# The exponentials of an octet as one ScalarE instruction over four PSUM banks

### What is the reference?

```python
# first block: cross-attention to 77 context tokens
scores = jnp.einsum('bqhd,bkhd->bhqk', q, k) / jnp.sqrt(jnp.float32(dh))
attn = jax.nn.softmax(scores, axis=-1)
out = jnp.einsum('bhqk,bkhd->bqhd', attn, v).reshape(B, Lq, H)
# second block: self-attention, then cross-attention with a mask of the keys
s = jnp.einsum('bqhd,bkhd->bhqk', q, k) * scale
s = jnp.where(mask, s, jnp.finfo(s.dtype).min)
a = jax.nn.softmax(s, axis=-1)
return jnp.einsum('bhqk,bkhd->bqhd', a, v)
```

### What was edited?

The loop over two pairs of banks is gone: one instruction now takes all four banks, 2048 elements in each partition in place of twice 1024, and counts two on `exp_done` when it ends. Nothing else differs.

```diff
-                for pair in range(2):
-                    nc.scalar.activation(weights_e[0:self.keys, o % 2, 2 * pair:2 * pair + 2]
-                                         .rearrange("p i s q -> p (i s q)"),
-                                         ps[0:self.keys, 2 * pair:2 * pair + 2, :].rearrange("p i s -> p (i s)"),
-                                         ACT.Exp, bias=key_bias[0:LC, self.b:self.b + 1] if self.layer else 0.0,
-                                         scale=SCALE).then_inc(exp_done.sem, 1)
+                nc.scalar.activation(weights_e[0:self.keys, o % 2].rearrange("p i s q -> p (i s q)"),
+                                     ps[0:self.keys, 0:GROUPS, :].rearrange("p i s -> p (i s)"), ACT.Exp,
+                                     bias=key_bias[0:LC, self.b:self.b + 1] if self.layer else 0.0,
+                                     scale=SCALE).then_inc(exp_done.sem, 2)
```

### Where does the old version spend its time?

How to read it: one execution, slowest core, us unless ns; L and a number is a source line. 1 busy time by engine, 2 the same in 40 slices (tenths; PEclk the granted TensorE clock), 3 DMA queues, 4 the chain that set the end, 5 groups by cost and what they waited for, 6 DMA issues and landing times.

```text
span 980.7 us, 18800 instructions
## 1 busy us (share of the span) xinstructions
PE 892.6 (91%) x7939; PEld 531.4 (54%) x7940; DVE 583.5 (59%) x1216; ACT 419.1 (43%) x523; POOL 146.1 (15%) x267
## 2 busy tenths in 40 slices
PE   7799999787988899999989999999998999988976
PEld 5466555444554455655654556655654556646635
DVE  5657686747767774565785864567645766650110
ACT  2323332223442454376235684376324684471220
POOL 3311111111111021011130210011200101010010
PEclk7979999999999999999999999999999999999989
DMA  8520000000000000000010000000000000000000
GB/s 287 195 85 2 1 2 2 1 1 2 1 2 2 1 1 1 23 22 2 1 44 2 1 2 1 22 2 1 1 23 1 1 2 1 23 1 22 1 22 25
DMA packets 15388, 20.35 MB, mean 21 GB/s; under 512 B 856, under 2 KB 13378, under 8 KB 15298
## 3 DMA queue, kind: packets, MB, share of 16 engines
q1 hardware_dynamic: 15199, 19.05, 5.9%
q10 hardware_dynamic: 99, 0.03, 0.0%
HBM read 14.88 MB, written 4.19 MB: 19 GB/s over the span
## 4 chain that ended last, share of the span: by engine, by line
PE 75%; DVE 12%; ACT 6%; issue 2%; POOL 0%; DVEq 0%; ACTq 0%
PE ps L1822 12%; PE ps L1801 10%; PE ps L1122 9%; PE ps L1065 8%; PE ps L1213 8%; PE ps L1349 8%; PE ps L1157 8%; DVE neg_max L1080 5%; ACT arena L1138 4%; PE ps L1060 3%; PE ps L1126 2%; PE ps L1318 2%; PE ps L1116 2%; DVE tile_max L1260 1%; DVE arena L1287 1%
## 5 line engine op out<-in xcount | busy, mean ns | idle before, releaser
L1080 DVE TENSOR_REDUCE neg_max<-ps 128x16 f32<-128x1232 f32 (+1 forms) x96 | 165.2, 1722 | 94.9 <-PE ps L1065 94.3
L1138 ACT ACTIVATE arena<-ps 77x1024 f32<-77x1024 f32 (+1 forms) x128 | 123.8, 1018 | 183.9 <-PE ps L1126 183.7
L1167 DVE STREAM_TRANSPOSE arena<-ps 128x512 f32<-128x512 f32 x96 | 68.4, 712 | 107.9 <-PE ps L1157 107.7
L1801 PE MATMUL ps<-arena,w 128*128 128x512 f32 x256 | 123.9, 617 | 7.8 <-ACT arena L1329 7.5
L1822 PE MATMUL ps<-w_gated,arena 128*128 128x256 f32 x512 | 115.7, 382 | 5.0 <-ACT arena L1807 5.0
L1822 PEld LDWEIGHTS ps<-w_gated,arena 128*128 128x128 f32 x512 | 95.7, 190 | 25.1 <-issue 11.1
L1138 ACT ACTIVATE arena<-ps,key_bias 77x1024 f32<-77x1024 f32 x64 | 67.5, 1104 | 80.4 <-PE ps L1126 80.3
L1122 PE MATMUL ps<-arena,k_ctx_all 32*77 32x256 f32 x1024 | 82.3, 408 | 12.1 <-DVE neg_max L1080 11.6
L1329 ACT ACTIVATE arena<-ps,affine 128x512 f32<-128x512 f32 x64 | 46.2, 774 | 91.1 <-PE ps L1318 81.1
L1801 PEld LDWEIGHTS ps<-arena,w 128*128 128x128 f32 x256 | 46.5, 195 | 56.9 <-issue 49.3
L1830 DVE TENSOR_TENSOR arena<-arena,ps 128x256 f32<-128x256 f32 x32 | 13.5, 421 | 104.5 <-PE ps L1822 101.6
(11 more groups left out here) (158 smaller groups left out, 1250.8 us busy)
## 6 DMA issues: line engine op xcount, KB each, us to landing
out<-arena SPq DMA_DIRECT2D x8, 512.0 KB, 2.9
arena<-in_x SPq DMA_DIRECT2D x4, 512.0 KB, 4.0
arena<-in_x SPq DMA_DIRECT2D x2, 1024.0 KB, 7.2
w<-in_mlp_W SPq DMA_DIRECT2D x2, 1024.0 KB, 10.9
w_gated<-in_adaLN_W SPq DMA_DIRECT2D x1, 1536.0 KB, 12.1
arena<-in_mask SPq DMA_DIRECT2D x1, 1024.0 KB, 11.0
arena<-in_adaLN_W SPq DMA_DIRECT2D x1, 768.0 KB, 13.0
w_qkv<-in_qkv_W SPq DMA_DIRECT2D x1, 768.0 KB, 7.8
```

What stands on the lines that cost most here:

```text
L1080: nc.vector.tensor_reduce(peaks[:, self.n % 2, h, :, :, 2 * m:2 * m + 2], ps[:, bank:bank + GROUPS, 0:4 * self.keys].rearrange("p i (t s k ...
L1138: nc.scalar.activation(weights_e[0:self.keys, o % 2, 2 * pair:2 * pair + 2] .rearrange("p i s q -> p (i s q)"), ps[0:self.keys, 2 * pair:2 ...
L1167: nc.vector.transpose(out_t[:, o % 2], ps[:, 4, :]).then_inc(out_read.sem, 1)
L1801: last = nc.tensor.matmul(bank_of(self.unit), w_1[:, c, self.f * P:(self.f + 1) * P], xT_mlp[:, c, :], start=(c == 0), stop=(c == C - 1))
```

### What were the times without the change?

| What | Before |
|---|---|
| median of 3 runs | 984.06 us (978.62 to 984.52) |
| profiled execution, its own time | 983.02 us |
| span in the profile | 980.7 us |
| mean granted TensorE clock | 0.967 |
| TensorE matmuls busy | 892.6 us (91%) |
| VectorE busy | 583.5 us (59%) |
| ScalarE busy | 419.1 us (43%) |
| GpSimd busy | 146.1 us (15%) |
| chain that ended last: TensorE, VectorE, ScalarE | 75%, 12%, 6% |

### What happened to the run time?

The edit cost 1.6% of the run time.

The changed kernel takes 998.45 us (median of 4 runs, 995.52 to 998.93) against 983.57 us (median of 4) before, about 15 us slower. The ratio is 1.0156, with a 95% interval of 1.0129 to 1.0184.

What follows compares the result with a forecast made beforehand. TensorE was taken to bound the kernel. Savings of 4.5 + 5.4 = 10 us if every octet were exposed, about 5 us with half, cut to 3.3 us for VectorE waits, took 984.06 us to 980.8 us, range 975.5 to 985.5 us.

Steps and rivals of the forecast that it cites:

- That TensorE is the bound, and that the exponentials matter where it waits for them: TensorE matmuls busy 91% of the span; weight loads waited for the exponentials 49 times, 42.7 us, about half of 96 octets.
- The length of the one instruction: ScalarE's exponential over 2048 elements: about 1.86 us against 1.93 us for the pair; with the bias 1.94 against 2.11 us.
- terms of 1.10 and 0.83 us: Parts of the long exponential's estimated length with the bias, summed there to 1.94 us; saving 0.17 us on 32 octets.
- No collision follows from it, as the order on every engine stays: Claim that instruction order on every engine is unchanged, so no collision follows; given no time.
- It only makes the pair shorter: ScalarE's two exponentials per octet: no wait removed, pair shortened by less than one instruction's fixed cost, since the two overlap.
- The named way to a slower kernel: Long four-bank instruction 0.2 us above the pair adds 10 us on 49 exposed octets: 994 us; slower by over 1%: 0.04.
- A saving near 3.3 us: Whole kernel: about 5 us with half the octets exposed, less some turned into waits for VectorE's reductions, leaves 3.3 us.

### Why was the prediction wrong?

The forecast was 980.8 us, 3.3 us faster, from two overlapping exponentials becoming one. Measured were 998.45 us against 983.57 us. The main cause is that 35 loads of ScalarE's function table, 1.283 us each, which had run, in part or whole, while ScalarE waited for the scores, now come after that wait: with them drawn ahead of it again, and all else as changed, the kernel took 985.88 us.

**That TensorE is the bound, and that the exponentials matter where it waits for them, held.** TensorE's weight loads waited 42.7 us for them before and 61.1 us after, and all of the increase stands at the 35 octets with a table load. It is not the loss one for one: of the 15.8 us between the profiled spans, 5.8 us came ahead of the first of these octets, most of it where the granted clock was lower, and the lag grew by 11.2 us from there to the last exponentials.

**The length of the one instruction held.** It was put at 1.86 us, and 1.94 us with the bias. The trace shows 1.875 and 1.964 us, in place of pairs of 1.93 and 2.11 us. (The forecast's terms of 1.10 and 0.83 us give 1.93, not 1.94; nothing hangs on it.)

**The step that failed is "No collision follows from it, as the order on every engine stays", together with "It only makes the pair shorter".** The order on ScalarE did not stay, and the table loads were no term of the sum at all. The diff also turned two counts of one on the semaphore `exp_done` into one count of two, and with that the wait for the scores left the exponential for an instruction ahead of it. ScalarE's table load, 1.283 us and 35 times in the run, had gone ahead of that wait and been hidden, in part or whole, under TensorE's work; now it comes after it. Idle time ahead of these loads went from 0.6 to 55.4 us. The runs show that this is the main cause: with the count alone set back to one and the long instruction kept, the kernel took 985.02 us (1.0029 of before); with the count alone made two and the short instructions kept, 996.62 us (1.0145); with the count of two kept and the load drawn ahead of the wait again, 985.88 us (1.0035). Line 1138 of the kernel before, which the diff changes, was taken to hold the exponentials and nothing else. Its trace has the 35 loads there too, with 0.6 us of idle time ahead of them, each started while TensorE was still scoring. The prediction didn't ask what kept them there. Why an exponential that counts two doesn't carry its wait is not shown.

The Trainium skill, "Perfetto Trace Analysis", section "Identifying Dependency Chains", says that an instruction that waits for several engines may have separate semaphore instructions put ahead of it. The traces show 94 of them before the change, for exponentials with two waits, though 93 of these wait for TensorE alone, on two semaphores. They show one more occasion: in the changed kernel two exponentials with a single wait got one as well when they counted two. The skill's "ScalarE: Activation LUTs", section "Step-by-step: what each stage is for", says that the compiler puts the load right before the activation. That agrees with the timeline, in which the exponential starts 1.30 us after its load does (355.05 to 356.35). Here a wait in an instruction of its own ahead of the exponential was ahead of the load too: all 35 loads of the changed kernel started behind the end of the scoring.

**The named way to a slower kernel had a near time and the wrong mechanism.** It gave 994 us for a long instruction 0.2 us above the pair. The instruction was 0.06 us below the pair, and 0.15 us with the bias, so the near time is chance.

**A saving near 3.3 us shows only between runs at an equal clock.** With one long instruction that counts one, the waits for it fell from 42.7 to 39.3 us, and at a granted clock of 0.965 three runs took 981.36 to 982.13 us against 983.36 to 985.68 us in three runs of the kernel before. Yet its median is 985.02 us against 982.67 us, and its runs were granted a lower clock: 0.9628 in the mean, against 0.9678. In the runs of the kernel before, two at 0.972 took 978.06 and 978.36 us and three at 0.965 took 983.36 to 985.68 us, so 0.007 of clock went with about 7 us; 0.005 less would be about 5 us (an estimate from these runs), and 5 less 3 is close to the 2.35 us that the medians differ by. The lower clock goes with the long instruction: the mean was 0.963 to 0.965 in the three kernels that have it (12, 10 and 4 runs), and 0.968 in the two that have the pair (23 and 5 runs). How the one would bring about the other is open.

### What carries over to other kernels?

A change of how an instruction signals can move where its wait stands: look at how many waits and counts an instruction carries before and after, not only at its length. Where ScalarE changes tables, find the loads in the timeline and ask what hides each one; a load that is hidden ahead of a wait loses its cover when the wait moves into an instruction in front of it. Two cheap cures worked here: to count one (985.02 us), or to have a tiny activation of the same function ahead of the wait (985.88 us). Neither beat the 982.67 us of the kernel before.

### What did the runs show of the hardware?

A ScalarE instruction that counted one carried the wait for its scores itself. All three kernels here whose exponentials counted two had that wait in an instruction ahead, whether over 1024 elements or 2048: that instruction took 2.48 to 2.54 us (median), against 0.017 us with a count of one. The separate wait and the 35 tiny activations together cost little: at a granted clock of 0.965 the one run with both took 984.14 us, against 981.36 to 982.13 us with a count of one and neither. The Trainium skill, "Trainium Kernel Development and Optimization", section "Key Constraints", says that compute semaphores go by 1. Here counts of two released their waiters, so the measurement decides that they work; the price was the place of the wait: with the count of two alone, the kernel took 996.62 us against 982.67 us.

The time of one and the same kernel followed its granted clock: 978.06 us at 0.972 and 985.68 us at 0.965 in the kernel before. Differences under half a per cent should be read beside that number.
